# Combine weights of two expert layers broadcast by DMA through a DRAM scratch instead of by TensorE

**Trace summary.** The page is one execution under the profiler, slowest core; times in us unless marked ns, Lnnn a source line. Parts: engine busy times, 40 slices in busy tenths (PEclk is TensorE's granted clock), DMA queues, the critical chain, the costliest instruction groups (busy, mean ns, idle before and its releaser), DMA issues.

```text
span 342.3 us, 5133 instructions; the slowest of 8 cores (337.0 to 342.3 us)
## 1 busy us (share of the span) xinstructions
PE 271.4 (79%) x1830; PEld 201.8 (59%) x1830; DVE 216.5 (63%) x672; ACT 126.2 (37%) x289; POOL 109.3 (32%) x160
## 2 busy tenths in 40 slices
PE   0748488999959999699988998789768986694663
PEld 0416356876746777368866887577536763472253
DVE  5467578534796637975687857657463766756354
ACT  1425124553425632255224432154224424531331
POOL 2272201423634216443334324251024314303110
PEclk9967678999998999999999999899975999876768
DMA  6989000000000000540000000000000000000000
GB/s 180 330 289 327 11 0 2 4 0 0 2 1 0 2 0 2 152 178 2 0 2 0 2 1 3 1 0 2 2 1 0 2 0 0 0 3 15 0 0 15
DMA packets 4072, 13.10 MB, mean 38 GB/s; under 512 B 1200, under 2 KB 2064, under 8 KB 3664
## 3 DMA queue, kind: packets, MB, share of 16 engines
q1 hardware_dynamic: 4048, 12.78, 11.6%
HBM read 12.52 MB, written 0.26 MB: 37 GB/s over the span
## 4 chain that ended last, share of the span: by engine, by line
PE 49%; issue 18%; DVE 17%; ACT 7%; POOL 7%; DMA 1%; POOLq 0%; DVEq 0%; ACTq 0%
PE ps L1488 7%; PE ps L1489 6%; PE ps L1503 5%; PE ps L1469 3%; POOL work L1572 3%; PE ps L724 3%; PE ps L733 3%; PE ps L716 2%; PE ps L1825 2%; PE ps L616 2%; DVE work L1582 2%; PE ps L581 1%; DVE work L1589 1%; POOL attn L693 1%; PE ps L640 1%
## 5 line engine op out<-in xcount | busy, mean ns | idle before, releaser
L1572 POOL TENSOR_TENSOR work<-work 128x256 f32<-128x256 f32 x64 | 46.8, 742 | 80.3 <-DVE work L1589 58.5
L1582 DVE SCALAR_TENSOR_TENSOR work<-work,ps 128x256 f32<-128x256 f32 x88 | 36.8, 418 | 45.6 <-ACT work L1545 45.2
L1545 ACT ACTIVATE work<-ps 128x256 f32<-128x256 f32 x88 | 33.7, 383 | 60.5 <-PE ps L1489 60.4
L1503 PE MATMUL ps<-work,raw 128*128 128x256 f32 x176 | 53.7, 395 | 2.5 <-POOL work L1572 2.1
L1488 PE MATMUL ps<-yT_expert,raw 128*128 128x256 f32 x144 | 46.7, 407 | 7.1 <-DVE work L1589 7.1
L1489 PE MATMUL ps<-yT_expert,raw 128*128 128x256 f32 x144 | 44.5, 392 | 0.0
L1589 DVE SCALAR_TENSOR_TENSOR work<-work,ps 128x256 f32<-128x256 f32 x88 | 36.8, 418 | 2.4
L1503 PEld LDWEIGHTS ps<-work,raw 128*128 128x128 f32 x176 | 30.7, 193 | 8.4 <-POOL work L1572 3.6
L1488 PEld LDWEIGHTS ps<-yT_expert,raw 128*128 128x128 f32 x144 | 25.1, 198 | 16.2 <-DVE work L1589 12.3
L1489 PEld LDWEIGHTS ps<-yT_expert,raw 128*128 128x128 f32 x144 | 28.5, 198 | 4.2
L1535 ACT ACTIVATE work<-ps 128x512 f32<-128x512 f32 x32 | 19.1, 598 | 17.4 <-PE ps L1469 17.3
(11 more groups left out here) (248 smaller groups left out, 516.7 us busy)
## 6 DMA issues: line engine op xcount, KB each, us to landing
raw<-in_experts SPq DMA_DIRECT2D x3, 1152.0 KB, 20.6
raw<-in_experts SPq DMA_DIRECT2D x4, 768.0 KB, 9.9
raw<-in_experts SPq DMA_DIRECT2D x2, 960.0 KB, 11.8
w_x<-in_w_x SPq DMA_DIRECT2D x1, 896.0 KB, 15.8
w_c<-in_w_c SPq DMA_DIRECT2D x1, 576.0 KB, 9.4
raw<-in_experts_up SPq DMA_DIRECT2D x1, 512.0 KB, 10.0
raw<-in_experts_down SPq DMA_DIRECT2D x1, 512.0 KB, 11.1
rows<-in_rows SPq DMA_DIRECT2D x1, 408.0 KB, 6.9
```

What stands on the lines that cost most here:

```text
L1503: nc.tensor.matmul(d_bank[:, 0:GC], weight(K, p, j, 2), V.prod[chunk_number(p, g, j) % PRODS], start=j == 0, stop=j == J - 1).then_inc(K.d ...
L1545: act.activation(V.th[n % 2], K.bank[n % 2][:, 0:GC], ACT.Tanh, scale=0.5).then_inc(K.th_ready.sem, 1)
L1572: pool.tensor_tensor(prod, prod, V.c[:, r, :], ALU.mult).then_inc(K.hid_made.sem, 1)
L1582: dve.scalar_tensor_tensor(out=V.gate[n % 2], in0=V.th[n % 2], scalar=1.0, in1=bank[:, 0:GC], op0=ALU.add, op1=ALU.mult).then_inc(K.gate_m ...
```

**Starting point.**

| what | value |
| --- | --- |
| time, median of 3 | 344.01 us (343.24 to 346.63) |
| profiled execution | 344.05 us; its slowest core's span 342.3 us |
| TensorE matmuls busy | 271.4 us, 79% of the span |
| VectorE busy | 216.5 us, 63% |
| ScalarE busy | 126.2 us, 37% |
| GpSimd busy | 109.3 us, 32% |
| chain that ended last, by engine | TensorE 49%, issue 18%, VectorE 17%, ScalarE 7%, GpSimd 7%, DMA 1% |

**Computes.**

```python
scores = sigmoid(x @ gate_w.T)                       # 32 experts, top 6 within the 4 best of 8 groups
combine = zeros((T, 32)).at[arange(T), topk_idx].add(tw)
for gu, dn, c in experts:                            # every token through every expert
    acc += c[:, None] * ((silu(x @ gu[:64].T) * (x @ gu[64:].T)) @ dn.T)
out = acc + shared_expert(x)
```

**Change tried.** For layers one and two the selector matmuls and ScalarE's copies go. The transposed weights (experts by tokens) are copied from PSUM to SBUF, stored to a DRAM scratch by the DMA queue of SyncE, and loaded back with every row broadcast over partitions, in 4 pieces (layer one, each in two halves) or 2 (layer two). The queue's order becomes: the store and load for the first group, the expert weights of layer two, and so on. GpSimd waits for a piece in place of ScalarE's copy. Layer three keeps the selector matmuls. Bank 3 becomes a third gate/up bank in layers one and two; the front of the experts moves to attention's bank 7, so that attention waits at its first use of that bank for the router of the expert group before. Products have 14 buffers, not 8; the down projections begin later and end as before. Small extra matmuls of 8 columns ahead of attention's score and output matmuls (`tiled_first`) are dropped; the context matmuls of layers three and four use other banks.

```diff
-PRODS = 8
+PRODS = 14
+SPREAD_PIECES = {F0: 4, F1: 2}
+FRONT_BANK = CD
...
+    spread_weights(nc, sp, K, F0, 0)
     load_experts(F1)
-
+    spread_weights(nc, sp, K, F0, 1)
+    spread_weights(nc, sp, K, F1, 0)
     sp.wait_ge(K.down_done.sem, K.down_done.ended(F0, 1))
     load_experts(F2)
     load(K.w1, "experts_up_3", K.experts_loaded[F3])
     load(K.w2, "experts_down_3", K.experts_loaded[F3])
+    spread_weights(nc, sp, K, F1, 1)
...
+def spread_weights(nc, sp, K, p, g):
+
+    V, E, n = K.v[p], EXPERTS[p], SPREAD_PIECES[p]
+    sp.wait_ge(K.cwT_ready.sem, K.cwT_ready.value(p, g, 1))
+    m = 2 if p == F0 else 1
+    for x in range(m):
+        sp.dma_start(K.scratch[p][g][x * E // m:(x + 1) * E // m, :], K.cw_rows[x:E:m, :]).then_inc(K.c_stored.sem, 16)
+    before = previous(p, g, (F0, F1))
+    if before:
+        sp.wait_ge(K.hid_made.sem, K.hid_made.ended(*before))
+    sp.wait_ge(K.c_stored.sem, K.c_stored.ended(p, g))
+    rows, each = K.scratch[p][g], SPREADS[p] // n
+    for i in range(n):
+        for x in range(m):
+            part = half(x) if m == 2 else slice(0, P)
+            first = x * SPREADS[p] + i * each
+            sp.dma_start(V.c[part, i * each:(i + 1) * each, :],
+                         rows[first:first + each, :].unsqueeze(0).to_broadcast([P // m, each, GC]))\
+                .then_inc(K.c_loaded[p][g][i], 16)
...
+def front_finished(pe, K, p, g):
+
+    before = previous(p, g, ATTENTION)
+    if before is None or p == A3 and g == 1:
+        return
+    q, h = (before[0] + 1, before[1])
+    if q == F0:
+        pe.wait_ge(K.logits_ready.sem, K.logits_ready.value(q, h, 1))
+    else:
+        pe.wait_ge(K.route_steps.sem, K.route_steps.value(q, h, 1))
...
+UP_BANKS = (0, 1, 3)
+
+
+def up_bank(p, g, j):
+
+    n = chunk_number(p, g, j)
+    return UP_BANKS[n % 3] if p != F2 else n % 2
...
+DOWN_FROM = 9.5
...
-    return L + 7.2 + j * (J - 5.9) / (J - 1)
+    return L + DOWN_FROM + j * (J + 1.3 - DOWN_FROM) / (J - 1)
...
     for k in range(SPREADS[p] // 2):
...
-            last = mm(r_bank[:, x * GC:(x + 1) * GC], K.sel[p][:, 2 * k + x, :], K.cwT[p][:, :], start=True, stop=True)
+            last = mm(bank[:, x * GC:(x + 1) * GC], K.sel[:, 2 * k + x, :], K.cwT[:, :], start=True, stop=True)
...
-        before = chunk_before(p, g, j, 2)
+        before = chunk_before(p, g, j, 2 if p == F2 else 3)
...
-        pool.wait_ge(K.c_ready.sem, K.c_ready.value(p, g, r // 2 + 1))
+        piece, fresh = divmod(r, SPREADS[p] // SPREAD_PIECES[p])
+        if fresh == 0 and (p == F0 or (j - SH) % 2 == 0):
+            pool.wait_ge(K.c_loaded[p][g][piece], 32 if p == F0 else 16)
```

More of the change, by code:

```diff
@@ L227, in allocate @@
     K.yc_made = signal("yc_made", {F2: ROUTED[F2]})
-    K.c_psum = signal("c_psum", {p: SPREADS[p] // 2 for p in CHUNKS})
-    K.c_ready = signal("c_ready", {p: SPREADS[p] // 2 for p in CHUNKS})
+    K.c_psum = signal("c_psum", {F2: SPREADS[F2] // 2})
+    K.c_ready = signal("c_ready", {F2: SPREADS[F2] // 2})
+    K.c_stored = signal("c_stored", {F0: 32, F1: 16})
+    K.c_loaded = {p: [[once(f"c_loaded_{p}_{g}_{i}") for i in range(SPREAD_PIECES[p])] for g in range(GROUPS)]
+                  for p in SPREAD_PIECES}
     K.down_done = signal("down_done", CHUNKS | {F3: E3})
@@ L237, in allocate @@
     K.cw_psum = signal("cw_psum", per(1, *CHUNKS))
-    K.cw_steps = signal("cw_steps", per(1, *CHUNKS))
+    K.cw_steps = signal("cw_steps", per(1, F2))
     K.cwT_ready = signal("cwT_ready", per(1, *CHUNKS))
@@ L311, in allocate @@
     K.rn_b, K.wmean = sb("rn_b", [P, P]), sb("wmean", [P, E3])
[L312 to L315, removed]
+    K.sel = sb("sel_ones", [P, 8, P], F32R)
+    K.cwT = sb("cwT", [P, GC], F32R)
+    K.cw_rows = sb("cw_rows", [32, GC])
+    K.scratch = {p: nc.dram_tensor(f"c_scratch_{p}", (GROUPS, EXPERTS[p], GC), F32, kind="Internal").ap()
+                 for p in SPREAD_PIECES}
     K.diag = sb("diag", [P, HP])
@@ L336, in allocate @@
     K.attn = sb("attn", [P, 7200])
-    K.work = sb("work", [P, 8192])
+    K.work = sb("work", [P, 39 * GC])
     K.ps = ctx.enter_context(nc.psum_tensor("ps", [P, 8, 512], F32))
@@ L423, in carve @@
         V.prod = [V.take(w, GC) for _ in range(PRODS)]
-        V.th = [V.take(w, GC) for _ in range(2)]
+        V.th = [V.take(w, GC) for _ in range(3)]
         V.gate = [V.take(w, GC) for _ in range(2)]
@@ L611, in attention_banks_free @@
         pe.wait_ge(done.sem, done.ended(*before))
-def tiled_first(nc, K, bank, stationary, moving):
-    nc.tensor.matmul(bank[:, 0:8], stationary, moving, start=True, stop=True)
+def front_finished(pe, K, p, g):
[7 more added lines that the diff above has]
+        pe.wait_ge(K.route_steps.sem, K.route_steps.value(q, h, 1))
 def small_context_tensor(nc, pe, K, p, at):
@@ L712, in scores @@
         kbd = V.kbd[i].rearrange("p y h k -> p y (h k)")
-        tiled_first(nc, K, bank[banks[0]], V.q[half(0), i * P:(i + 1) * P], kbd[half(0), 0, 0:8])
         for y in range(2):
@@ L748, in small_tensor @@
     attention_banks_free(pe, K, p, g)
+    if (p, g) == (A1, 0):
+        pe.wait_ge(K.k3_ready, 1)
     pe.wait_ge(L.y_ready.sem, L.y_ready.value(p, g, 1))
@@ L756, in small_tensor @@
     pe.wait_ge(L.yT_ready.sem, L.yT_ready.value(p, g, 1))
+    front_finished(pe, K, p, g)
     mm(bank[CD][:, 0:GC], W["q"], K.yT_a[:, :], start=True, stop=True).then_inc(K.q_psum.sem, 1)
@@ L885, in small_vector @@
     added(1)
+CONTEXT_BANKS = (CA, CB, CC, CA, CB, CC, CA, CB)
 def l2_context_tensor(nc, pe, K):
     W, mm, c = K.w[A2], nc.tensor.matmul, K.cT[A2]
-    banks = (CA, CB, CC, CD)
+    banks = CONTEXT_BANKS
     for j in range(PAIRS2):
@@ L895, in l2_context_tensor @@
             attention_banks_free(pe, K, A1, 0)
+        if j >= 3:
+            pe.wait_ge(K.k2_ready, j - 2)
         mm(K.bank[banks[j]], W["k"][:, j * P:(j + 1) * P], c[:, :], start=True, stop=True).then_inc(K.k2_psum, 1)
@@ L900, in l2_context_tensor @@
         yield CONTEXT + PAIRS2 + t
-        pe.wait_ge(K.k2_ready, t + 1)
+        if t == 0:
+            pe.wait_ge(K.k2_ready, 2)
+        elif t <= 2:
+            pe.wait_ge(K.k2_ready, t + 2)
+        if t == 3:
+            pe.wait_ge(K.v2_ready, 1)
         for y in range(2):
             for h in range(2):
-                last = mm(K.bank[banks[t]][half(h), y * n:(y + 1) * n], c[:, t * P + y * SEQ:t * P + (y + 1) * SEQ],
+                last = mm(K.bank[banks[PAIRS2 + t]][half(h), y * n:(y + 1) * n], c[:, t * P + y * SEQ:t * P + (y + 1) * SEQ],
                           w[:, :, h, :], start=True, stop=True)
@@ L918, in l2_context_scalar @@
         act.activation(K.vd[A2][:, t, :, :, 0:DH2],
-                       K.bank[banks[t]].rearrange("p (y j d) -> p y j d", y=2, j=PAIRS2), ACT.Copy).then_inc(K.v2_ready, 1)
+                       K.bank[banks[PAIRS2 + t]].rearrange("p (y j d) -> p y j d", y=2, j=PAIRS2), ACT.Copy).then_inc(K.v2_ready, 1)
 S_L2 = ((CC, CD), (CA, CB))
@@ L938, in scores @@
     def scores(i):
-        tiled_first(nc, K, bank[S_L2[i][0]], V.q[half(0), 0, i * P:(i + 1) * P], K.k2[half(0), 0, 0:8])
         for j in range(PAIRS2):
@@ L958, in weighted @@
         n, t = DH2 + 1, TG * g + i
-        tiled_first(nc, K, bank[O_L2[i][0]], V.pT[i][half(0), 0, :], K.vd[A2][half(0), t, 0, 0, 0:8])
         for j in range(PAIRS2):
@@ L1107, in l3_context_tensor @@
     for t in range(TILES):
-        last = mm(K.bank[CA][:, t * D:(t + 1) * D], c[:, t * P:(t + 1) * P], W["kc"], start=True, stop=True)
+        last = mm(K.bank[CC][:, t * D:(t + 1) * D], c[:, t * P:(t + 1) * P], W["kc"], start=True, stop=True)
     last.then_inc(K.k3_psum, 1)
@@ L1113, in l3_context_tensor @@
             n = (2 * t + y) % 4
-            last = mm(K.bank[(CC, CD)[t // 2]][half(0), n * D:(n + 1) * D], c[:, t * P + y * SEQ:t * P + (y + 1) * SEQ],
+            last = mm(K.bank[(CA, CB)[t // 2]][half(0), n * D:(n + 1) * D], c[:, t * P + y * SEQ:t * P + (y + 1) * SEQ],
                       W["vc"], start=True, stop=True)
     last.then_inc(K.v3_psum, 1)
-    yield at + 4
+    yield at + 3.2
     pe.wait_ge(K.k3_normed, 1)
     for t in range(TILES):
-        last = nc.tensor.transpose(K.bank[CB][:, t * P:(t + 1) * P], K.v[A3].knormed[:, t, :], K.ident[:, :])
+        last = nc.tensor.transpose(K.bank[CC][:, t * P:(t + 1) * P], K.v[A3].knormed[:, t, :], K.ident[:, :])
     last.then_inc(K.k3T_psum, 1)
@@ L1127, in l3_context_scalar @@
     act.wait_ge(K.k3_psum, 1)
-    act.activation(V.kraw.rearrange("p t d -> p (t d)"), K.bank[CA], ACT.Copy).then_inc(K.k3_raw, 1)
+    act.activation(V.kraw.rearrange("p t d -> p (t d)"), K.bank[CC], ACT.Copy).then_inc(K.k3_raw, 1)
     yield at + 0.6
-    act.activation(V.ksq.rearrange("p t d -> p (t d)"), K.bank[CA], ACT.Square).then_inc(K.k3_raw, 1)
+    act.activation(V.ksq.rearrange("p t d -> p (t d)"), K.bank[CC], ACT.Square).then_inc(K.k3_raw, 1)
     yield at + 1.5
@@ L1133, in l3_context_scalar @@
```

(91 more changed lines are left out.)

**After the run.** Faster: a run takes 3.2% less time than it did.

The changed kernel takes 332.79 us (median of 4 runs, 331.98 to 334.09), the kernel before 343.62 us beside it (341.65 to 346.63): a ratio of 0.9681, with a 95% interval of 0.960 to 0.976. In the profiled executions the median span of the 8 cores went from 339.1 to 328.5 us. Some executions fall into a slower state, in which the cores of one die show a lower granted clock, so every median further down is of the fast runs alone, and the steps that an expectation took from medians of all runs (0.3, 3.3, 4.4 and 5.1 us) differ from those given here.

What follows compares the result with a forecast made beforehand. TensorE, taking its instructions in order, was held to set the pace in the expert loops of layers one and two. Sum: 344 - 9.5 (pairs) - 3 (third bank) + 3.5 (new waits) = 335 us, range 326 to 346 us.

Steps and rivals of the forecast that it cites:

- the selector pairs: Layers one and two, TensorE: 24 pairs of 0.43 us leave its line, 10.3 us, of which some 9.5 us come back.
- the third bank: Gate and up matmuls, layers one and two: of 7.1 us waited for VectorE, 3 us counted as gain.
- new waits: Attention's first use of its fourth bank waits for the router of the group before: seven times 0.5 us, 3.5 us lost.
- only delayed the tanh behind them: ScalarE loses 24 copies of 0.60 us, said to have delayed only its tanh; no term in the sum.
- the clock: Milder way to lose: emptier TensorE stretches may fall to clock 0.83 from 1.00, giving back part of the gain; unsized.
- The strongest rival: Weights land late in all four groups, GpSimd's multiplications pile up, 4 us each: 351 us; slower by over 1% had 0.15.
- store and load together: Weights' way through DRAM, per group of layer one: store 1.6 us, load 7.5 us, about 11 us in all, covered by fourteen buffers.

**Why the prediction was right in its time and wrong in its terms.**

335 us was forecast and 332.8 us measured, inside the range of 326 to 346 us. The sum came out by errors that cancelled, which was luck: of its three terms, 9.5 us for the selector pairs, 3 us for the third bank and 3.5 us against for new waits, none came as sized, and two parts of the gain had no term.

**The main cause.** The kernel became 10.8 us faster because instructions left the in-order lists of TensorE and ScalarE: 20 small matmuls ahead of attention's score and output matmuls, and the selector pairs with their copies. With the small matmuls alone dropped from the kernel before it took 338.09 us, 4.9 us less than the 342.97 us beside it; put back alone into the changed kernel they cost 4.6 us (337.35 us). With gate and up in two banks instead of three, the pairs back cost 3.6 us (332.70 to 336.34 us) and the copies behind them 4.1 us more (340.4 us, with a wide spread). The granted clock has a share in these last two steps: between cores whose clock was the same stretch by stretch, in one profiled execution of each kernel, they were 1.6 to 1.9 and 2.0 us up to the end of layer two. The small matmuls' share is firmer: by the median of the cores, averaged over the runs, they are worth 5.6 us in the kernel before and 5.5 us in the changed one. With all of these back the kernel took 343.26 us, as before the change (0.998 of it, 0.994 to 1.002).

**The selector pairs were sized at 0.43 us each, 10.3 us in all, of which 9.5 should come back.** Mis-sized: put back they cost 3.6 us, and 1.6 to 1.9 us between cores of equal clock. The distance from a pair's own record to the next instruction was taken for its cost. That record begins while the matmul ahead is still running: from the up matmul to the instruction after it are 0.43 us without a pair and 0.67 us with one, so a pair adds 0.24 us, and part of that falls into waiting. The profile could have told it, since in the kernel before the up matmul (L1489) starts at 68.13 us, the pair (L1469) at 68.37 and the next matmul at 68.80:

```profile
68.13 0.59 PE L1489 MATMUL ps<-yT_expert,raw 128*128 128x256 f32 x2
68.37 0.59 PE L1469 MATMUL ps<-cwT,sel_pairs 128*128 128x256 f32 x2
68.80 0.59 PE L1503 MATMUL ps<-work,raw 128*128 128x256 f32 x2
```

The Trainium skill, "FP8 and Floating Point Precision", section "TensorE Precision Notes", says that a true FP32 product takes 4 passes and a reduced-precision one reads the value cut to fewer bits. An estimate by the 4 passes: 256 columns are 1,024 cycles, 0.43 us at 2.4 GHz. The trace agrees with that for the gate and up matmuls (0.43 us). It also shows both matmuls of a selector pair, whose operands are declared float32r in the kernel, adding 0.24 us together.

**ScalarE's copies "only delayed the tanh behind them", and had no term.** They delayed TensorE too. The next pair waited for the copy, and the gate matmuls waited behind that pair: 0.69 us in one case, 1.6 us in all. Put back behind the pairs, the copies made the kernel 4.1 us longer; between cores of equal clock 2.0 us of that are theirs, and the remainder is not shown to be.

**The small matmuls had no term.** The diff dropped them and the prediction passed over them, since 8 columns look like nothing. They were the largest single part. In the trace of the kernel before, mostly 0.31 us pass from each to the score or output matmul behind it (106.35 to 106.66 us), in the 6 places behind a wait and in the 14 others alike; where nothing was waited for, a score matmul started 0.84 us after a down matmul with a small matmul between them and 0.52 us after it without. 20 times 0.31 is 6.2 us, against 4.6 and 4.9 measured. The Trainium skill, "TensorEngine Tiling (Array Packing)", section "Key Properties", says that a change of tiling mode drains TensorE. The rows agree so far as the small matmul has a shape of its own (64*128 between the 128*128 of the experts and the 64*64 of the scores); how much of the 0.31 us is a drain no run here separates. A change of shape stays without the small matmul, and there the 0.52 us stand against 0.43 us between two expert matmuls.

**The third bank was counted at 3 us.** In the time of the kernel it gave nothing measurable (332.70 us with two banks, 332.79 us with three). The 7.1 us of the gate matmuls' waits for VectorE did vanish from the page, and 1.9 us of it showed in the loops of layers one and two, 1.1 us between cores of equal clock; behind them the kernel with three banks ran at a lower median clock, 0.82 against 0.85. The prediction had named the clock as a way to lose part of the gain; whether the third bank lowers it is not shown.

**New waits of attention for the router of the group before, at its fourth bank, were counted at 3.5 us, seven times 0.5.** The code has six such waits, and in the trace of the changed kernel TensorE shows none of them: no core has a wait of attention's matmuls for a router step. No run took them away alone. In sum with the transfers, the later down projections and the 14 products they come to nothing measurable: all of that stayed in the kernel that took 343.26 us with the rest put back.

**The strongest rival, weights landing late in all four groups, came in its condition and not in its price.** It was put at 4 us a group, 16 us in all. GpSimd did wait for a piece in every group. The profile shows three such waits, 11.5 us in all:

```profile
POOL work L1646 <- DMA work<-c_scratch: 11.5, 3, 4.7
```

The wait of the first group it puts down to VectorE, but the first product had been ready since 46.7 us, and the second load, which completes the first piece, landed at 60.6 us:

```profile
52.04 1.19 SPq L523 DMA_DIRECT2D c_scratch<-cw_rows  x2
55.17 4.96 SPq L533 DMA_DIRECT2D work<-c_scratch  x8
```

```profile
60.70 7.09 POOL L1646 TENSOR_TENSOR work<-work 128x256 f32<-128x256 f32 x10 [19.64 <-DVE work L1663]
```

GpSimd then works off ten products without a break, and the gate and up matmuls had gone on meanwhile. So TensorE's down matmuls waited 3.2 us for GpSimd, little more than the 2.1 us of before:

```profile
L1575 PE MATMUL ps<-work,raw 128*128 128x256 f32 x176 | 51.9, 390 | 3.6 <-POOL work L1646 3.2
```

About 11 us had been forecast for store and load together, though 1.6 and 7.5 us add up to 9.1. From the store's issue to the first product of layer one are 8.7 us (52.04 to 60.70 us), to the landing of the last of the eight loads 15.8 us (67.8 us). The transfers were slower than forecast, and the products waiting in their buffers covered it.

**What to carry to other kernels.**

Cost an instruction by how far it moves the start of its successor, measured from the instruction ahead of it and against a place where it is missing; its own record overlaps its neighbours. Give every line that a diff drops a term, the tiny ones above all: here a matmul of 8 columns in a shape of its own moved its successor by 0.31 us, behind a wait and in a packed stretch alike. When a sum comes out, put its parts back one by one and all together, for a total can be right while each part is wrong. Before a step of a few us is put down to a change of the code, compare cores of equal granted clock: the same stretch of one kernel took 116.9 us at 0.88 and 122.0 us at 0.80.

**What the runs showed that was not expected.**

A matmul of 8 columns held its successor up by 0.31 us, more than the 0.24 us that two selector matmuls of 256 columns added. Broadcasting 2 MB of weights per group of layer one from DRAM in pieces of 256 KB, 5.8 us to landing by the median, while expert weights were loaded behind them (162 GB/s from 60 to 90 us), left TensorE at 30.00 of 30 us busy (29.74 us before).
